# A graph-attention layer with routed experts: the turned one-hot matrix of the edge stage made by compare instead of by transposes

### What does this kernel compute?

```python
x_l = (x @ Wl + bl).reshape(N, HEADS, OUT_DIM)      # 8 heads of 32
x_r = (x @ Wr + br).reshape(N, HEADS, OUT_DIM)
s = leaky_relu(x_l[src] + x_r[dst], 0.2)
e = einsum('ehd,hd->eh', s, att)
m = segment_max(e, dst)
p = exp(e - m[dst])
denom = segment_sum(p, dst)
out = segment_sum((p / denom[dst])[:, :, None] * x_l[src], dst)
...                                                 # norm, ELU, residual
...                                                 # top-1 of 8 experts, residual
```

### What does the change do?

The destinations of a block are loaded a second time, broadcast to all partitions (`dstb`), and VectorE compares them with the node of each partition (`basep`, the window's start plus the partition's number). This writes `hotT` directly, in three column groups of 512, two blocks ahead and at another place in VectorE's program (`make_turned`, before the wait for `v_made`). The transposes, their PSUM tile and the copies of `copy_hotT` are gone, and `hotTb` is cast from `hotT` in SBUF. The preparation of `xrp`, `dst8` and `rel` moves along with the compare; the window is loaded three blocks ahead instead of two.

```diff
             def load_window(k, r, extra):
                 sp.dma_start(dsti[:, r, :], ...).then_inc(win_in[r], 16)
+                sp.dma_start(dstb[:, r, :], dstv[one(which(k, extra)), :, :].rearrange("o p j -> o (p j)").to_broadcast([P, BLOCK])).then_inc(win_in[r], 16)
...
                     if ahead_win:
-                        q = (r + 2) % RING
-                        if not (isinstance(k, int) and k == k0):
-                            sp.wait_ge(xrp_made, k)
-                            settle()
-                            sp.wait_ge(rel_made, 2 * k)
-                            settle()
-                        load_window(k + 2, q, extra)
+                        sp.wait_ge(hott_made, 3 * k + 3)
+                        settle()
+                        sp.wait_ge(linear_kept, k + 1)
+                        settle()
+                        load_window(k + 3, r, extra)
...
-            def make_hot(k, r, u):
+            def make_turned(k, r, u):
-                dve.wait_ge(win_in[r], 48 * (u + 1))
+                dve.wait_ge(win_in[r], 64 * (u + 1))
...
-                dve.tensor_copy(m[:, r, HEADS:2 * HEADS], xrw[:, r, D:XW])
                 dve.tensor_copy(xrp[:, r, 0, :], xrw[:, r, 0:D]).then_inc(xh_made, 1)
-                dve.tensor_copy(dst8[:, r, :, :], ...).then_inc(rel_made, 1)
+                dve.tensor_copy(dst8[:, r, :, :], ...)
                 dve.tensor_scalar(rel[:, r, :], dsti[:, r, :], base[:, r, 0:1], None, ALU.subtract).then_inc(rel_made, 1)
-                dve.wait_ge(rel_made, 2 * k + 2)
+                dve.tensor_tensor(basep[:, r, :], base[:, r, :], pid[:], ALU.add).then_inc(basep_made, 1)
                 dve.wait_ge(xh_made, k + 1)
                 dve.tensor_tensor(xrp[:, r, 1, :], xrw[:, r, 0:D], xrp[:, r, 0, :], ALU.subtract).then_inc(xrp_made, 1)
+                dve.wait_ge(basep_made, k + 1)
+                for g in range(G):
+                    dve.tensor_scalar(hotT[:, r, 512 * g:512 * g + 512].rearrange("p (j e) -> p j e", j=4), dstb[:, r, :].rearrange("p (e j) -> p j e", j=C)[:, 4 * g:4 * g + 4, :],
+                                      basep[:, r, 0:1], None, ALU.is_equal).then_inc(hott_made, 1)
+
+            def keep_linear(r):
+                dve.tensor_copy(m[:, r, HEADS:2 * HEADS], xrw[:, r, D:XW]).then_inc(linear_kept, 1)
+
+            def make_hot(k, r, u):
+                dve.wait_ge(rel_made, k + 1)
...
                     dve.tensor_tensor(rh[:, :, 2, 0:HEADS], rrest[:], rh[:, :, 1, 0:HEADS], ALU.subtract).then_inc(rl_made, 1)
+                if a and ahead > 1:
+                    make_turned(k + 2, (r + 2) % RING, u + 1 if r >= 1 else u)
+                if b:
                     dve.wait_ge(v_made, k)
...
-                if a and ahead:
+                if a and ahead > 0:
                     make_hot(k + 1, (r + 1) % RING, u + 1 if r == 2 else u)
+                if a and ahead > 1:
+                    if b:
+                        dve.wait_ge(m_made, k)
+                    keep_linear((r + 2) % RING)
...
         def _(act):
-            def copy_hotT(k, r, u):
-                for g in range(G):
-                    act.wait_ge(ot_tr, 3 * k + g + 1)
...
-                    act.copy(hotT[:, r, 512 * g:512 * g + 512], psot[:, g, :]).then_inc(ot_copied, 1)
...
                     for g in range(G):
-                        act.copy(hotTb[:, r, 512 * g:512 * g + 512], psot[:, g, :]).then_inc(otb_copied, 1)
+                        act.wait_ge(hott_made, 3 * k + g + 1)
+                        act.copy(hotTb[:, r, 512 * g:512 * g + 512], hotT[:, r, 512 * g:512 * g + 512].bitcast(F32)).then_inc(otb_copied, 1)
...
         def _(pe):
-            def turn_hot(k, r, u):
-                for g in range(G):
-                    pe.wait_ge(hot_made, 3 * k + g + 1)
...
-                    for c_ in range(4):
-                        last = pe.transpose(psot[:, g, P * c_:P * c_ + P], hot[:, r, 4 * g + c_, :], identr[:])
-                    last.then_inc(ot_tr, 1)
...
                     if h == 0:
-                        pe.wait_ge(ot_copied, 3 * k + g + 1)
+                        pe.wait_ge(hott_made, 3 * k + g + 1)
...
-                if a and ahead:
-                    turn_hot(k + 1, (r + 1) % RING, u + 1 if r == 2 else u)
```

More of the change, by code:

```diff
@@ L165, in edges @@
         ring = lambda n: [sem(f"{n}{r}") for r in range(RING)]
-        idx = sb("idx", [P, RING, C], I32); dsti = sb("dsti", [P, RING, C], I32); base = sb("base", [P, RING, 1])
+        idx = sb("idx", [P, RING, C], I32); dsti = sb("dsti", [P, RING, C], I32); dstb = sb("dstb", [P, RING, BLOCK], I32); basep = sb("basep", [P, RING, 1]); pid = sb("e_pid", [P, 1]); base = sb("base", [P, RING, 1])
         xrw = sb("xrw", [P, RING, XW]); xrp = sb("xrp", [P, RING, 2, D], F32R); xl = sb("xl", [P, RING, C, XW]); px = sb("px", [P, RING, C, HEADS, HS])
@@ L180, in edges @@
         t2 = sb("t2", [P, HEADS * HS]); ones_and_zeros = sb("ones_and_zeros", [P, C, 3])
-        ident = sb("ident2", [P, P]); identr = sb("identr", [P, P], F32R); ones = sb("ones2", [P, P]); iota = sb("iota2", [P, P])
+        ident = sb("ident2", [P, P]); ones = sb("ones2", [P, P]); iota = sb("iota2", [P, P])
         tab = sb("tab", [1, 2, BLOCKS + EXTRA + 1], I32)
-        psz = ps("psz", [P, 2, 512]); psot = ps("psot", [P, G, 512], F32R); pss = ps("pss", [P, 512]); psv = ps("psv", [P, 512]); psa = ps("psa", [P, 512])
+        psz = ps("psz", [P, 2, 512]); pss = ps("pss", [P, 512]); psv = ps("psv", [P, 512]); psa = ps("psa", [P, 512])
         ps_e = pss[:, 0:96]
@@ L190, in edges @@
         consts = sem("consts2"); cz = sem("cz2"); oz = sem("oz"); attin = sem("attin")
-        hot_made = sem("hot_made"); ot_tr = sem("ot_tr"); ot_copied = sem("ot_copied"); z_made = sem("z_made"); s_made = sem("s_made"); e_made = sem("e_made"); e_copied = sem("e_copied")
+        hot_made = sem("hot_made"); hott_made = sem("hott_made"); basep_made = sem("basep_made"); linear_kept = sem("linear_kept"); z_made = sem("z_made"); s_made = sem("s_made"); e_made = sem("e_made"); e_copied = sem("e_copied")
         rel_made = sem("rel_made"); xh_made = sem("xh_made"); xrp_made = sem("xrp_made")
@@ L196, in edges, with nothing @@
         block = ctx.enter_context(nc.Block())
+        def nothing(k0):
+            pass
         def pipeline(eng, slot, first_hot, k0, n):
-            first_hot(k0, 0, k0 // RING)
+            first_hot(k0)
             for k in range(3):
@@ L207, in pipeline @@
             for r in range(RING):
-                slot(kk + r, r, kk // RING, a=True, b=True, c=True, ahead=r < 2)
+                slot(kk + r, r, kk // RING, a=True, b=True, c=True, ahead=2 - r)
             slot(k0 + n, 0, (k0 + n) // RING, a=False, b=True, c=True)
@@ L254, in run @@
                     load_idx(k0 + k, k, extra)
-                for k in range(2):
+                for k in range(3):
                     load_window(k0 + k, k, extra)
@@ L292, in run @@
                 for r in range(RING):
-                    slot(kk + r, r, kk // RING, True, True, True, ahead_idx=False, ahead_win=r == 0)
+                    slot(kk + r, r, kk // RING, True, True, True, ahead_idx=False, ahead_win=False)
                 slot(k0 + n, 0, (k0 + n) // RING, False, True, True, False, False)
@@ L306, in _ @@
             pool.iota(iota[:], [[1, P]], base=0, channel_multiplier=0, allow_small_or_imprecise_dtypes=True).then_inc(consts, 1)
+            pool.iota(pid[:], [[0, 1]], base=0, channel_multiplier=1, allow_small_or_imprecise_dtypes=True).then_inc(consts, 1)
             def gathers(k, r, u, free=True):
@@ L340, in _ @@
             dve.wait_ge(cz, 2)
-            dve.tensor_copy(identr[:], ident[:]).then_inc(consts, 1)
             dve.wait_ge(consts, 4)
-            def make_hot(k, r, u):
-                dve.wait_ge(win_in[r], 48 * (u + 1))
+            def make_turned(k, r, u):
+                dve.wait_ge(win_in[r], 64 * (u + 1))
                 if not (isinstance(k, int) and k < 3):
                     dve.wait_ge(et_made, k - 2)
-                if not (isinstance(k, int) and k < 3):
                     dve.wait_ge(z_made, 6 * (k - 2))
-                dve.tensor_copy(m[:, r, HEADS:2 * HEADS], xrw[:, r, D:XW])
+                    dve.wait_ge(otb_copied, 3 * (k - 2))
                 dve.tensor_copy(xrp[:, r, 0, :], xrw[:, r, 0:D]).then_inc(xh_made, 1)
-                dve.tensor_copy(dst8[:, r, :, :], dsti[:, r, :].unsqueeze(2).to_broadcast([P, C, HEADS])).then_inc(rel_made, 1)
+                dve.tensor_copy(dst8[:, r, :, :], dsti[:, r, :].unsqueeze(2).to_broadcast([P, C, HEADS]))
                 dve.tensor_scalar(rel[:, r, :], dsti[:, r, :], base[:, r, 0:1], None, ALU.subtract).then_inc(rel_made, 1)
-                dve.wait_ge(rel_made, 2 * k + 2)
+                dve.tensor_tensor(basep[:, r, :], base[:, r, :], pid[:], ALU.add).then_inc(basep_made, 1)
                 dve.wait_ge(xh_made, k + 1)
```

(44 more changed lines are left out.)

### What does the profiler show before the change?

The page is one execution under the profiler, slowest core; times in us unless marked ns, Lnnn a source line. Parts: engine busy times, 40 slices in busy tenths (PEclk is TensorE's granted clock), DMA queues, the critical chain, the costliest instruction groups (busy, mean ns, idle before and its releaser), DMA issues. The chain is left out here.

```text
span 3986.7 us, 86473 instructions
## 1 busy us (share of the span) xinstructions
PE 3705.5 (93%) x26099; PEld 2987.5 (75%) x26100; DVE 2525.6 (63%) x7425; ACT 1707.1 (43%) x3025; POOL 2196.8 (55%) x2106
## 2 busy tenths in 40 slices
PE   7849999999999999999999999999599999779998
PEld 3418888888888888888888888887244444368887
DVE  8955676676676676676676676676577777412222
ACT  1104444444444444444444444443366666522222
POOL 5637666666666666666666666663122222234443
PEclk9978999999999999999999999999799999889999
DMA  8854444444444444444444444444455556356664
GB/s 255 285 169 118 109 112 108 109 112 108 110 112 108 109 112 108 109 112 108 109 112 108 109 112 107 109 112 68 135 181 191 178 178 198 105 160 181 179 181 139
DMA packets 376949, 540.63 MB, mean 136 GB/s; under 512 B 103834, under 2 KB 280243, under 8 KB 376733
## 3 DMA queue, kind: packets, MB, share of 16 engines
q0 software_dynamic: 101376, 296.04, 27.5%
q1 hardware_dynamic: 275517, 243.92, 20.1%
HBM read 387.92 MB, written 154.71 MB: 136 GB/s over the span
## 5 line engine op out<-in xcount | busy, mean ns | idle before, releaser
L317 POOL DMA_INDIRECT xl<-xl_d,idx x1584 | 1668.2, 1053 | 790.9 <-issue 443.5
L468 ACT ACTIVATE s<-psz 128x512 f32<-128x512 f32 x792 | 473.4, 598 | 1133.7 <-PE psz L537 1132.6
L555 PE MATMUL psa<-px,hot 128*128 128x264 f32 x3168 | 839.5, 402 | 5.2 <-DVE px L443 5.2
L548 PEld LDWEIGHTS pss<-att_sb,s 128*128 128x128 f32 x6336 | 772.6, 192 | 11.7 <-ACT s L468 1.1
L548 PE MATMUL pss<-att_sb,s 128*128 128x8 f32 x6336 | 763.5, 247 | 0.7 <-ACT s L468 0.7
L555 PEld LDWEIGHTS psa<-px,hot 128*128 128x128 f32 x3168 | 564.4, 191 | 75.5 <-DVE px L443 5.3
L535 PE MATMUL psz<-hotT,xrp 128*128 128x512 f32 x1584 | 583.4, 449 | 25.2 <-ACT hotT L459 14.7
L537 PEld LDWEIGHTS psz<-ident,xl 128*128 128x128 f32 x3168 | 396.6, 141 | 108.6 <-issue 1.4
L537 PE MATMUL psz<-ident,xl 128*128 128x128 f32 x3168 | 477.0, 273 | 0.0
L443 DVE TENSOR_TENSOR px<-xl,px 128x1536 f32<-128x1536 f32 x264 | 451.3, 1750 | 1.3 <-ACT px L493 1.3
L1492 PE MATMUL x_psy<-wd,x_hT 128*128 x1680 | 398.2, 380 | 0.1
(11 more groups left out here) (235 smaller groups left out, 5083.1 us busy)
## 6 DMA issues: line engine op xcount, KB each, us to landing
H_d<-hrow SPq DMA_DIRECT2D x50, 1024.0 KB, 4.3
xl<-xl_d,idx POOLq DMA_INDIRECT x1584
st<-st_d SPq DMA_DIRECT2D x132, 136.0 KB, 2.2
st_d<-new SPq DMA_DIRECT2D x132, 136.0 KB, 1.9
xrw<-xr_d SPq DMA_DIRECT2D x132, 132.0 KB
n_st<-st_d SPq DMA_DIRECT2D x25, 544.0 KB, 6.1
x_row<-routed_d SPq DMA_DIRECT2D x105, 129.0 KB, 2.9
xl_d<-lr SPq DMA_DIRECT2D x25, 528.0 KB
```

What stands on the lines that cost most here:

```text
L317: pool.indirect_dma_start(xl[:, r, j, :], None, xl_d[:, :], bass.IndirectOffsetOnAxis(idx[:, r, j:j + 1], 0)).then_inc(xl_in[r][j // 4], 16)
L468: act.activation(s[:, h, 512 * g:512 * g + 512], psz[:, h, :], ACT.Relu, scale=0.8).then_inc(s_made, 1)
L548: last = pe.matmul(ps_e[:, HEADS * j:HEADS * j + HEADS], s[:, h, P * j:P * j + P], att_sb[:, h, :], start=h == 0, stop=h == 1)
L555: last = pe.matmul(psa[:, 0:HEADS * HS], hot[:, qc, j, :].bitcast(F32), px[:, qc, j, :, :].rearrange("p h f -> p (h f)"), start=j == 0, st ...
```

### How long did it take before?

| | |
|---|---|
| time, median of 3 runs | 3992.06 us (3990.98 to 3994.44) |
| the profiled execution's own time | 3988.82 us |
| its span in the trace | 3986.7 us |
| TensorE busy over the span | 3705.5 us (93%) |
| VectorE, ScalarE, GpSimd busy over the span | 2525.6, 1707.1, 2196.8 us |
| blocks of the edge stage (loads of `st`) | 132 |
| from 1000 to 2000 us: TensorE, VectorE, ScalarE, GpSimd busy | 989.2, 697.0, 461.4, 677.0 us |
| from 1000 to 2000 us: granted TensorE clock, DMA share, DMA rate | 1.00, 0.41, 110 GB/s |

### What did the forecast say?

The prediction took TensorE to bound the edge stage. A gain of 173 us over 132 blocks, less some 35 us of new waiting at the split maximum, gave 3855 us, between 3805 and 3930 us.

### What happened to the run time?

The kernel now needs 3.4% less time.

| | before | after |
|---|---|---|
| time, median | 3991.52 us (4 runs, 3989.33 to 3994.44) | 3856.09 us (4 runs, 3851.21 to 3862.47) |
| ratio to before, 95% interval | | 0.9661 (0.9644 to 0.9679) |
| the profiled execution's span | 3986.7 us | 3851.3 us |
| from 1000 to 2000 us: VectorE, ScalarE busy | 697.0, 461.4 us | 832.0, 407.4 us |
| from 1000 to 2000 us: DMA rate | 110 GB/s | 161 GB/s |

The change won 135 us. The next lines of the timeline of the kernel after answer to the earlier trace rows: TensorE's scores at the end of a block and the first product of the next.

What follows compares the result with a forecast made beforehand.

Steps and rivals of the forecast that it cites:

- whole stage, all blocks: Edge stage, 132 blocks: 173 us won on TensorE less some 35 us of new waiting, giving 3855 us.
- TensorE's gain per block, "1.31 us": Turn between blocks: transposes and the wait for ScalarE copies leave TensorE's path, 1.31 us per block, 173 us in all.
- The overrun of VectorE, "1.0 us": Before the penalty row: 2.8 us of moved and new VectorE work overruns an idle stretch of 1.84 us by 1.0 us.
- The estimate of 0.56 us for one compare: New VectorE compares of 512 elements: 0.56 us each, 1.7 us for three, estimated from a 256-element cast of 0.28 us.
- The wait that follows, "0.1 to 0.3 us": TensorE waits for the later split maximum, 0.1 to 0.3 us per block, 13 to 40 us in all.
- The weighted rows are not later for the sums: Later in the block VectorE gets back the 1.02 us that moved away, so the weighted rows are not later.
- No charge for the broadcast load: Destinations' broadcast adds 786 KB per block to transfers at 110 GB/s, a block ahead: charged nothing beyond a little range.
- The strided compare, named as the way to a slower kernel: Stride-twelve compare at half rate: 3.4 us, overrun 2.7 us, TensorE waits 1.9 us, about 4070 us; slower had chance 0.09.

### Why was the prediction right in its outcome, and where its terms were off?

The main cause of the 135 us is the work that left TensorE. In the edge stage TensorE has hardly any free time (before the change it was busy 989.2 us of the 1000 from 1000 to 2000 us), and the twelve transposes per block were on its path: with them alone put back, while the ScalarE copies stayed away, the kernel took 3981.24 us against 3856.09 us changed and 3990.65 us before.

The prediction said 3855 us, and 3856.09 us were measured. It added up a gain on TensorE, from the transposes and the wait for the copies behind them, and a new wait at the split maximum (`mh`, the three bfloat16 parts of the maximum, which VectorE makes and TensorE hands back to the edges). The mechanism held; that the total agrees to 1 us is luck, since the errors of the terms cancel:

| term, per block | predicted | measured | read from |
|---|---|---|---|
| transposes off TensorE | 1.31 us with the wait below | 1.03 us | block of 18.62 us with the transposes back, 17.59 us changed |
| wait for the ScalarE copies | in the 1.31 us | 0.42 us | 18.69 us before less 17.24 us with no wait at the maximum, less 1.03 us |
| new wait at the split maximum | 0.1 to 0.3 us | 0.35 us | 17.59 us changed, 17.24 us with the preparation moved earlier |
| whole stage, all blocks | 173 - 35 = 138 us | 145 us, less 10 us at its ends | 131 intervals of 1.10 us, and the first and last block |

- **TensorE's gain per block, "1.31 us".** The mechanism held, the size did not: it was 1.45 us. The step that failed is the reading of the hole from the modelled end of a block's last scores (1530.53 us) to the first product of the next block (1531.84 us). From the start of those scores to the start of that product, the turn took 2.27 us and takes 0.81 us now. The split between its two parts was not made either: almost a third, 0.42 us, was a wait for the ScalarE copies, which the trace of before showed as a few tenths of idleness only. That share is a difference of block lengths; no run puts back the copies alone.
- **The overrun of VectorE, "1.0 us".** It was right: the work that moved ahead of the penalty (`pen`, the first row in which VectorE reads TensorE's sums) takes 2.8 us, in an idle stretch that was 1.84 us, and the penalty comes 1.1 us after the sums that it reads. The estimate of 0.56 us for one compare was low (0.67 us), but three in a row take 1.84 us together, since their records overlap, and that is near the 1.7 us of the sum.
- **The wait that follows, "0.1 to 0.3 us".** It was real, and somewhat larger: 0.35 us, 46 us over the stage. Moving 1 us of preparation to an earlier idle stretch of VectorE removed it and gave 3807.46 us. The trace of the changed kernel agrees: from 1000 to 2000 us, in 57 blocks, TensorE's weight loads idle 20.2 us in wait for the last row of the split maximum, 0.35 us per block; before the change the same loads idled 0.6 us in all.

```profile
L608 PEld LDWEIGHTS psv<-mh,hotTb 128*128 128x128 bf16 x684 | 20.9, 96 | 20.2 <-DVE mh L438 20.2
```

- **"The weighted rows are not later for the sums".** It held: from 1000 to 2000 us the waits of TensorE's matmuls in the changed kernel name the split maximum alone (the view counts little of it, as the weight loads in front of the matmuls take most of the wait). The one line of that view:

```profile
PE psv L608 <- DVE mh L438: 2.6, 16, 0.3
```

- **No charge for the broadcast load.** It held inside the stage: with 12 instead of 1536 destinations broadcast per block the kernel took 3863.85 us, no less than with all of them, although the transfers fell from 161 to 117 GB/s. At the start of the stage it costs some 2 us, as the next point but one tells.
- **The strided compare, named as the way to a slower kernel.** The stride does cost: 669 ns against 474 ns when the same number is read in order. But the cost is 0.2 us per compare: the three take 1.84 us together, not the 3.4 us of that rival, and the stage still gains. Reading in order gave 3812.83 us, close to the 3807.46 us, as both take away the same wait.
- **What the sum left out, the start of the stage.** Its two ends give back 10 us. The first penalty comes 5.2 us later. Of this, 0.75 us are there before the stage issues its first load; from that load to the first penalty it takes 44.7 us instead of 40.3 us. With the broadcast load all but removed it took 42.5 us, so the load accounts for about 2.2 us (one trace of each). Most of the rest is the moved preparation, which stands before the first penalty too: from the row that reads the first block's scores (`e_sb`) to the penalty it is 6.29 us after the change, 4.56 us before.
- **What the sum left out, the end of the stage.** The last blocks lose another 5 us: TensorE waits 5.65 us once, where before the change it waited 3.6 us at the like place. What is late there is the load of the state (`st`): VectorE waits 7.00 us for it, 4.94 us before the change. In the 20 us behind, TensorE's granted clock is 0.69 and 0.66 in two windows of 10 us, so that it runs at 1.2 GHz for a good part, where it had run at 2.4 GHz (1.00) until 2610 us. With the transposes put back TensorE waited at most 1.76 us there and the clock of the two windows behind was 1.00 and 0.83; with the broadcast load all but removed VectorE still waited 6.63 us, so that load is not the reason. Why the state comes late stays open. The wait of the changed kernel:

```profile
2618.61 0.42 PE L589 MATMUL psv<-ident,lastmax 96*128 96x96 f32 x1 [5.65 <-DVE lastmax L405]
```

The compare fits a rule of the Trainium skill only in part: the page "VectorE: DVE Perf Modes", in its section on the perf-mode tier table, gives `tensor_scalar` on fp32 operands in SBUF the factor 2, two elements per cycle; the input here is int32. By the formula that the section on the errata checks for fp32 `tensor_tensor`, (N + 151) cycles at 0.96 GHz, 512 elements at one per cycle would be 691 ns and at two per cycle 424 ns, an estimate. The measured 669 ns at the stride of twelve is near the first and 474 ns in order nearer the second; where the rule and the strided row differ, the row decides.

### What carries over to other kernels?

Here the work that left a saturated engine was worth its start-to-start time (1.03 us per block) plus the wait that it made (0.42 us). Measure such a hole from start to start, since modelled ends hide part of it: read from an end, it was 1.31 us. Work that is moved to an engine with spare time was free here only as far as it fitted the idle stretch where it was put: 2.8 us in a stretch of 1.84 us cost some 46 us, and splitting it over two idle stretches of the same engine won them back. The broadcast load, which repeats data on every partition, cost nothing where it was issued blocks ahead (17.59 us per block with it and almost without it), and some 2 us at the start of the stage.

### What did the runs show of the hardware that was not expected?

- VectorE's compare of 512 32-bit integers with a scalar per partition took 669 ns at a stride of twelve elements and 474 ns in order; types, count and shapes were the same.
- Twelve transposes of 128x128 in a row cost TensorE 1.04 us, 87 ns each, while the rows give one a mean of 253 ns. The Trainium skill, page "TensorE: Matmul & The Clock Gate", Part 4, gives 390 ns for a bf16 one in isolation and about 275 ns in a kernel. The rows' mean of 253 ns is near the latter; the price in a stream is a third of it, and here the price in a stream decided.
- Transfers at 161 GB/s with the broadcast load, instead of 117 GB/s almost without it, left the block at 17.59 us and the median time of a gather's issue at 947 ns.
